# Norms refined two chunks at a time, weight loads moved behind sends, rows fetched ahead of the last group

## The chip, the cores and the metric

The kernel runs on one core of a Trainium2 chip. The metric is the device time of one execution in microseconds. The kernel before took 1659.04 us, the median of 3 runs (1656.41 to 1661.37).

## What is computed

A layer of a transformer block, twice over, on x of 4 x 1024 tokens by 128 features:

```python
x = x + attn_a(layernorm(x))    # 16 heads of 8, causal; q, k, v, out with LoRA folded in
x = x + ffn(layernorm(x))       # 8 experts of 512, top 2, softmax gate
x = x + attn_b(layernorm(x))    # keys and values from a latent of 32, biases
x = x + ffn(layernorm(x))       # the same experts
```

`layernorm` subtracts the mean and divides by the square root of the variance plus 1e-5, over the 128 features. Attention is `softmax(q k^T / sqrt(8))` under a causal mask, times v, and an output product.

## The kernel before

Every stage is a block of its own: all engines meet at its end. One layer is `project`, `attention`, `close_attention`, `route`, `experts`. Tokens lie on the 128 partitions in 32 tiles; 4 tiles make a chunk of 512 tokens (N = 8 chunks).

**`project`** (blocks `pa` and `pb`) makes for each chunk: the norm of x (`Norm`), its transpose on TensorE (`turn`, L269, copied out by ScalarE, L274), the products with the weights (L489 to L507), and a split of q and k into three bf16 parts: ScalarE takes the first (L536/L538), VectorE the rest (L579), ScalarE the second (L545), GpSimd the third (L617). SyncE stores the parts to memory (L639), ten DMAs and 2.3 MB for a chunk, and before chunk 4's stores it issues group 0's loads (L349). Afterwards TensorE and VectorE begin the row maxima of group 0 (L424).

The norm has three pieces. `begin` on VectorE: four `bn_stats` (L207), four `bn_aggr` (L210), four small steps that give a first guess of 1/sqrt(v) (L215 to L223). `root` on GpSimd: three Newton steps, twelve 128x4 operations (L233 to L239), each waiting for the one before. `finish` on VectorE scales three of the chunk's tiles, and `help` on GpSimd the fourth (L249). The order on VectorE is `begin(c+2)`, `finish(c+1)`, then the rests of chunk c; on GpSimd `help(c+1)`, `root(c+2)`, then the third parts of chunk c.

In `pb` x has first to be completed (`Adder`): SyncE loads the two expert rows of each token (L295; 4 buffers, chunk c+4's load stands behind chunk c-1's stores), ScalarE scales the first (L303), GpSimd adds it (L310), VectorE adds the second (L317) as part of `begin`. ScalarE's scaling and GpSimd's add for chunk c+3 stand in their loops at chunk c, ahead of the gelu and of `help(c+1)`. There, `depth` (the buffers of parts) is 3 and 9 steps of the maxima are done in the block; in `pa` 4 and all of them.

**`attention`** (`aa`, `ab`) goes over 16 groups of 4 heads. TensorE makes scores (L934, L938), ScalarE their exponentials (L893), GpSimd masks the diagonal (L855), TensorE multiplies by v (L956); between these stand the row maxima of the next group, TensorE to VectorE (L373 to L403, L424). A group has 12 units in a fixed order (`BODY`). The maxima are turned on TensorE (L923), copied by ScalarE (L877), and sent by SyncE into the rows of q (`send`, L750, one for each half of a group); the scores of that half need them. SyncE's queue for group g is: send half 1, store the last output of group g-1 (L662), store the first output of g, send half 0 of g+1, load both halves of group g+2 (L349; group g+1's maxima steps wait on them at the start of g). `later` is a list of 13 weight loads (eleven small ones, then w1 and w2 of 2 MB each); they are issued at the start of `aa`, after the sends of group 0's first half and one group load. In `ab` it is empty.

The end: the softmax sums of sequences 0 to 2 are fetched back (`fetch_sums`, L668), inverted on VectorE (`invert`, L672), put to memory (`put_inverse`, L676), rows and spread inverses fetched (`fetch_rows`, L681; `fetch_inverse`, L687), and VectorE scales six chunks (L693). All of this is queued in the last group. `invert` stands on VectorE behind its last maxima.

**`close_attention`** (`oa`, `ob`) makes the output product (L1056), adds it to x (L1107), and norms, chunk by chunk; sequence 3's sums go the same way there.

Of the kernel before, what the change touches and what calls it, by code (L numbers as in the profile page):

```python
# [13 lines left out]
P = 128  # L14
D = 128
B = 4
# [162 lines left out]
NORM_STEPS = 12  # L179
# [3 lines left out]
class Norm:  # L183
# [3 lines left out]
    def __init__(self, nc, ctx, tag, x, xn, xnT, ident, one_and_half, banks):  # L187
# [6 lines left out]
        self.v, self.minus_half_v = sb("v", [P, 2, 4]), sb("minus_half_v", [P, 2, 4])  # L194
        self.bits = ctx.enter_context(nc.sbuf_tensor(f"{tag}_bits", [P, 2, 4], I32))
        self.w = sb("w", [P, 4])
        self.bank = [ctx.enter_context(nc.psum_tensor(f"{tag}_xT{i}", [P, CH], F32)) for i in range(banks)]
        self.steps, self.rooted, self.xn_ready, self.xn_pool = (sem("norm_steps"), sem("rooted"), sem("xn_ready"),
                                                                 sem("xn_pool"))
        self.turned, self.copied = sem("turned"), sem("copied")  # L200
        self.sems = [self.steps, self.rooted, self.xn_ready, self.xn_pool, self.turned, self.copied]

    def begin(self, dve, c, between=lambda i: None):

        nc, tiles, here = self.nc, range(4 * c, 4 * c + 4), slice(4 * c, 4 * c + 4)
        for t in tiles:
            nc.vector.bn_stats(self.stats[:, t, :], self.x[:, t, :]).then_inc(self.steps, 1)  # L207
        dve.wait_ge(self.steps, NORM_STEPS * c + 4)
        for t in tiles:
            nc.vector.bn_aggr(self.mv[:, t, :], self.stats[:, t, :]).then_inc(self.steps, 1)  # L210
        between(0)
        dve.wait_ge(self.steps, NORM_STEPS * c + 8)

        v, bits, y = self.v[:, c % 2, :], self.bits[:, c % 2, :], self.rstd[:, here]
        nc.vector.tensor_scalar(v, self.mv[:, here, 1], EPS, None, ALU.add).then_inc(self.steps, 1)  # L215
        nc.vector.tensor_scalar(self.minus_half_v[:, c % 2, :], self.mv[:, here, 1], EPS, -0.5, ALU.add,
                                ALU.mult).then_inc(self.steps, 1)
        between(1)
        dve.wait_ge(self.steps, NORM_STEPS * c + 10)
        nc.vector.tensor_scalar(bits, v.bitcast(I32), 1, None, ALU.logical_shift_right).then_inc(self.steps, 1)  # L220
        between(2)
        dve.wait_ge(self.steps, NORM_STEPS * c + 11)
        nc.vector.tensor_scalar(y.bitcast(I32), bits, -1.0, float(0x5F3759DF), ALU.mult, ALU.add).then_inc(self.steps, 1)  # L223

    def root(self, pool, c):

        nc, y, w, mult = self.nc, self.rstd[:, 4 * c:4 * c + 4], self.w[:], ALU.mult
        pool.wait_ge(self.steps, NORM_STEPS * (c + 1))
        for i in range(NEWTON):
            done = ROOT_STEPS * c + 4 * i  # L230
# [4 lines left out]
            nc.gpsimd.tensor_tensor(w, w, self.minus_half_v[:, c % 2, :], mult).then_inc(self.rooted, 1)  # L235
            pool.wait_ge(self.rooted, done + 2)
            nc.gpsimd.tensor_tensor(w, w, self.one_and_half[:], ALU.add).then_inc(self.rooted, 1)
            pool.wait_ge(self.rooted, done + 3)
            nc.gpsimd.tensor_tensor(y, y, w, mult).then_inc(self.rooted, 1)  # L239

    def finish(self, dve, c):

        dve.wait_ge(self.rooted, ROOT_STEPS * (c + 1))
        self.scale(self.nc.vector, c, range(4 - POOL_TILES), self.xn_ready)
# [7 lines left out]
    def help(self, pool, c):  # L252

        pool.wait_ge(self.rooted, ROOT_STEPS * (c + 1))
        self.scale(self.nc.gpsimd, c, range(4 - POOL_TILES, 4), self.xn_pool)
# [177 lines left out]
def project(nc, tag, x, xn, xnT, ident, one_and_half, x_in, results, v_sb, k, loaded, wq, wk,  # L433
# [5 lines left out]
    with ExitStack() as ctx:  # L439
# [9 lines left out]
        norm = Norm(nc, ctx, tag, x, xn, xnT, ident, one_and_half, banks=1)  # L449
# [151 lines left out]
        def _(pool):  # L601
# [94 lines left out]
def attention(nc, tag, v_sb, results, k, loaded, later, later_in, spent, x, bo, steps):  # L696
# [3 lines left out]

    SCALE = float(HD) ** -0.5
# [6 lines left out]
    with ExitStack() as ctx:  # L708
# [35 lines left out]
        def _(sp):  # L744
# [14 lines left out]
            for dst, src in later:  # L759
                sp.dma_start(dst, src).then_inc(later_in, 16)  # L760
# [12 lines left out]
            def step_and_load(g, par, first):  # L773
                step(g, par, first, False)
# [256 lines left out]
def close_attention(nc, tag, results, x, xn, xnT, xn_dram, wo, router, top, at, ident, one_and_half):  # L1031

    N = TILES // 4
    with ExitStack() as ctx:
# [5 lines left out]
        norm = Norm(nc, ctx, tag, x, xn, xnT, ident, one_and_half, banks=2)  # L1040
# [436 lines left out]
def hybrid_block(nc, a, out):  # L1477

    with ExitStack() as ctx:
# [7 lines left out]
        one_and_half = sb("one_and_half", [P, 4])  # L1487
# [200 lines left out]
```

## Time and profile before

| what | us |
|---|---|
| median of 3 runs | 1659.04 |
| the profiled execution | 1653.24 |
| its span | 1651.5 |
| TensorE, VectorE, ScalarE, GpSimd busy | 1369.8, 1093.5, 866.6, 706.2 |
| projection a, from its first statistics to its last maxima | 15 to 103 |
| attention a | 105 to 542 |
| projection b, from its first add to the next block | 823 to 917 |
| attention b | 917 to 1351 |

A row of a timeline gives start, length, engine (SPq and ACTq are the queues of DMAs that SyncE and ScalarE issue), line, operation, output and inputs, how many instructions were merged, and in brackets the idle time ahead of it and what ended that. PE is TensorE, DVE VectorE, ACT ScalarE, POOL GpSimd. The granted clock is a share of 2.4 GHz.

### The profile page before, as it was taken

To read this page: it belongs to the slowest core of one execution; us is meant where nothing else is said; L and a number is where in the kernel's file an instruction comes from. 1 tells how busy PE (TensorE), PEld (TensorE's weight loads), DVE (VectorE), ACT (ScalarE), POOL (GpSimd) and SP (SyncE) were. 2 spreads that over 40 slices of the span, in tenths; PEclk is the share of its full clock that TensorE was granted. 3 is DMA by queue.
4 is the path that set the end of the run, shared out by engine and by line. 5 is a ranking of instruction groups with operands and counts; after the bars stand their busy time and mean duration, and the time that the engine had idled before them with its cause. 6 is when DMAs were issued, how large, how long until landed. Compare 5 with 4: busy or idle time off the path is not lost. (4 is left out here: it accounts for less than half of the span.)

```text
span 1651.5 us, 40328 instructions
## 1 busy us (share of the span) xinstructions
PE 1369.8 (83%) x12204; PEld 755.3 (46%) x12205; DVE 1093.5 (66%) x2445; ACT 866.6 (52%) x1382; POOL 706.2 (43%) x1348
## 2 busy tenths in 40 slices
PE   3658999999998657989566899999999967699982
PEld 2323334334342637878523243433433326488771
DVE  5757898989983872222176798899989837522223
ACT  2416777777777013333244377777777741233333
POOL 6611223222232526777575122322323325377774
PEclk9758999999999558999868699999999985599996
DMA  4952222222224201111359222221222142011116
GB/s 125 316 189 105 73 66 66 68 65 71 69 63 105 68 20 44 51 49 52 78 178 316 88 73 69 64 73 59 77 63 69 43 110 76 14 51 52 50 51 166
DMA packets 146064, 143.87 MB, mean 87 GB/s; under 512 B 21136, under 2 KB 130896, under 8 KB 145744
## 3 DMA queue, kind: packets, MB, share of 16 engines
q1 hardware_dynamic: 134576, 122.71, 24.0%
q0 software_dynamic: 9216, 18.89, 3.9%
q10 hardware_dynamic: 2208, 1.51, 0.3%
q8 instruction: 29, 0.48, 0.1%
q14 instruction: 35, 0.29, 0.1%
HBM read 71.47 MB, written 70.78 MB: 86 GB/s over the span
## 5 line engine op out<-in xcount | busy, mean ns | idle before, releaser
L424 DVE TENSOR_REDUCE ways<-ab_ring 128x2 f32<-128x512 f32 (+2 forms) x558 | 351.6, 685 | 43.5 <-PE ab_ring L373 25.4
L424 DVE TENSOR_REDUCE ways<-aa_ring 128x2 f32<-128x512 f32 (+2 forms) x540 | 340.6, 685 | 57.9 <-PE aa_ring L373 33.2
L893 ACT ACTIVATE aa_prob<-aa_st 128x1024 f32<-128x1024 f32 (+3 forms) x384 | 294.8, 808 | 84.9 <-PE aa_st L938 80.3
L893 ACT ACTIVATE ab_prob<-ab_st 128x1024 f32<-128x1024 f32 (+3 forms) x384 | 294.8, 808 | 80.7 <-PE ab_st L938 76.0
L855 POOL TENSOR_SCALAR_AFFINE_SELECT aa_prob<-aa_prob 128x512 f32<-128x512 f32 x128 | 81.2, 634 | 306.2 <-ACT aa_prob L893 306.2
L855 POOL TENSOR_SCALAR_AFFINE_SELECT ab_prob<-ab_prob 128x512 f32<-128x512 f32 x128 | 81.2, 634 | 280.2 <-ACT ab_prob L893 280.2
L956 PE MATMUL aa_pv<-aa_prob,v 128*32 128x512 f32 (+3 forms) x1536 | 159.0, 503 | 1.4 <-POOL aa_prob L855 0.9
L956 PE MATMUL ab_pv<-ab_prob,v 128*32 128x512 f32 (+3 forms) x1536 | 158.5, 501 | 1.4 <-POOL ab_prob L855 0.9
L934 PE MATMUL aa_st<-qL,kL 48*128 48x512 bf16 (+3 forms) x768 | 133.9, 333 | 19.9 <-DMA qS<-aa_mrow 13.5
L934 PE MATMUL ab_st<-qL,kL 48*128 48x512 bf16 (+3 forms) x768 | 133.7, 331 | 6.4 <-ACT ab_mrow L877 4.1
L938 PE MATMUL aa_st<-qS,kS 48*128 48x512 bf16 (+3 forms) x768 | 132.4, 329 | 0.0
L938 PE MATMUL ab_st<-qS,kS 48*128 48x512 bf16 (+3 forms) x768 | 132.0, 327 | 0.0
L1403 DVE TENSOR_SCALAR eb_w1e<-w 128x512 f32 x72 | 31.2, 434 | 110.7 <-PE eb_h L1363 109.1
L1403 DVE TENSOR_SCALAR ea_w1e<-w 128x512 f32 x72 | 31.0, 430 | 110.6 <-PE ea_h L1363 108.3
L1418 ACT ACTIVATE ea_hs<-ea_h 128x512 f32<-128x512 f32 x72 | 43.0, 597 | 94.6 <-PE ea_h L1363 94.6
L1418 ACT ACTIVATE eb_hs<-eb_h 128x512 f32<-128x512 f32 x72 | 43.0, 597 | 94.3 <-PE eb_h L1363 94.3
L1332 POOL DMA_INDIRECT ea_xg<-xn_rows,take x72 | 71.3, 990 | 30.5 <-issue 21.6
L1332 POOL DMA_INDIRECT eb_xg<-xn_rows,take x72 | 70.8, 984 | 30.4 <-issue 21.6
L1363 PE MATMUL eb_h<-eb_xT,eb_w1e 128*128 128x128 f32 x576 | 82.5, 287 | 0.0
L1372 PE MATMUL ea_y<-w,ea_hs 128*128 x576 | 82.2, 286 | 0.0
L1372 PE MATMUL eb_y<-w,eb_hs 128*128 x576 | 82.2, 286 | 0.0
L1337 POOL DMA_INDIRECT expert_rows<-eb_yo,give x72 | 71.1, 987 | 25.8 <-issue 19.8
(342 smaller groups left out, 2451.7 us busy)
## 6 DMA issues: line engine op xcount, KB each, us to landing
qL<-qL_parts SPq DMA_DIRECT2D x124, 96.0 KB
kL<-kL_parts SPq DMA_DIRECT2D x124, 96.0 KB
attention_rows<-aa_oT SPq DMA_DIRECT2D x32, 256.0 KB, 2.0
attention_rows<-ab_oT SPq DMA_DIRECT2D x32, 256.0 KB, 2.1
qS<-qS_parts SPq DMA_DIRECT2D x124, 48.0 KB
kS<-kS_parts SPq DMA_DIRECT2D x124, 48.0 KB
w<-in_w SPq DMA_DIRECT2D x2, 2048.0 KB, 12.2
xnT<-attention_rows SPq DMA_DIRECT2D x8, 512.0 KB, 6.6
```

The source lines that it names most:

```text
L424: self.nc.vector.tensor_reduce(dst, src, AX.X, ALU.max).then_inc(free, 1)
L855: nc.gpsimd.affine_select(out=diag, in_=diag, compare_op=ALU.is_ge, fill=fill, base=0, pattern=[[0, HG], [1, P]], channel_multiplier=-1).t ...
L893: nc.scalar.activation(prob[u % PBUF][:, ROWG * x:ROWG * (x + 1), 0:n], st[bank][:, :, 0:n], ACT.Exp, scale=SCALE).then_inc(st_free, 1)
L934: nc.tensor.matmul(st[bank][:, r, 0:n], kL[par][rows, s, keys], qL[par][rows, c, s, queries], start=True, stop=False, skip_group_check=True)
L938: last = nc.tensor.matmul(st[bank][:, r, 0:n], kS[par][rows, s, keys], qS[par][rows, c, s, queries], start=False, stop=True, skip_group_ch ...
L956: made = nc.tensor.matmul(pv[VW * h:VW * (h + 1), off:off + n], v[par][:, j, h, :], prob[w % PBUF][:, h, 0:n], start=(j == 0), stop=True, ...
L1332: pool.indirect_dma_start(xg[t % UNROLL][:], None, xn_dram, bass.IndirectOffsetOnAxis(take[:, t:t + 1], 0)).then_inc(gathered[t % UNROLL], 16)
L1337: pool.indirect_dma_start(y_dram, bass.IndirectOffsetOnAxis(give[:, t:t + 1], 0), yo[t % UNROLL][:], None).then_inc(put[t % UNROLL], 16)
L1363: last = nc.tensor.matmul(h_bank[r % 2][:, f * P:(f + 1) * P], w1e[r % 2][:, f * P:(f + 1) * P], xT[r % 2][:], start=True, stop=True)
L1372: last = nc.tensor.matmul(y_bank[r % 2][:, 0:D], hs[r % 2][:, f, :], w2[:, bass.ds(e, 1), f, :], start=(f == 0), stop=(f == FC - 1))
L1403: nc.vector.tensor_scalar(w1e[r % 2][:], w1[:, bass.ds(e, 1), :].rearrange("p e f -> p (e f)"), 1.0, None, ALU.mult).then_inc(w1_ready, 1)
L1418: nc.scalar.activation(hs[r % 2][:].rearrange("p f s -> p (f s)"), h_bank[r % 2][:], ACT.Gelu).then_inc(h_ready, 1)
```

## The change

`Norm` takes a `span`: 2 in both projections, 1 in `close_attention`. With 2, `begin`, `root` and their tensors cover two chunks (8 tiles, 8 columns); `finish` and `help` stay by chunk. `begin` for the next two chunks stands at even chunks on VectorE. In `pb` it includes the second adds of both. GpSimd's root stands at even chunks.

In `attention`, SyncE issues the small weights in group 0 between the send of half 1 and the store of the first output, w1 behind all of group 0's sends, w2 behind those of group 13. The sums and rows are fetched ahead of the last group's steps; the inverses are put and fetched inside it, behind its send.

```diff
-    def begin(self, dve, c, between=lambda i: None):
-        nc, tiles, here = self.nc, range(4 * c, 4 * c + 4), slice(4 * c, 4 * c + 4)
+    def begin(self, dve, m):
+        nc, n = self.nc, self.n          # n = 4 * span
+        tiles, here, done = range(n * m, n * (m + 1)), slice(n * m, n * (m + 1)), (2 * n + 4) * m
...
-    def root(self, pool, c):
-        nc, y, w, mult = self.nc, self.rstd[:, 4 * c:4 * c + 4], self.w[:], ALU.mult
-        pool.wait_ge(self.steps, NORM_STEPS * (c + 1))
+    def root(self, pool, m):
+        nc, n, w, mult = self.nc, self.n, self.w[:], ALU.mult
+        y = self.rstd[:, n * m:n * (m + 1)]
+        pool.wait_ge(self.steps, (2 * n + 4) * (m + 1))
...
     def finish(self, dve, c):
-        dve.wait_ge(self.rooted, ROOT_STEPS * (c + 1))
+        dve.wait_ge(self.rooted, ROOT_STEPS * (c // self.span + 1))
...
-            def begin(c):
+            def begin(m):
                 if adder is None:
-                    if c % 2 == 0:
-                        dve.wait_ge(x_in[c // 2], 16)
+                    dve.wait_ge(x_in[m], 16)
                 else:
-                    for i in range(4):
-                        adder.add_second(dve, c, i)
-                    dve.wait_ge(adder.added, 4 * (c + 1))
-                norm.begin(dve, c)
+                    for c in (2 * m, 2 * m + 1):
+                        for i in range(4):
+                            adder.add_second(dve, c, i)
+                    dve.wait_ge(adder.added, 8 * (m + 1))
+                norm.begin(dve, m)
             begin(0)
-            begin(1)
             norm.finish(dve, 0)
             for c in range(N):
-                if c + 2 < N:
-                    begin(c + 2)
+                if c % 2 == 0 and c + 2 < N:
+                    begin(c // 2 + 1)
...
             norm.help(pool, 0)
-            norm.root(pool, 1)
...
-                if n % 2 == 0 and c + 2 < N:
-                    norm.root(pool, c + 2)
+                if n % 4 == 0 and c + 2 < N:
+                    norm.root(pool, c // 2 + 1)
...
             send(0, 0)
             load(1, 1, 1)
-            for dst, src in later:
-                sp.dma_start(dst, src).then_inc(later_in, 16)
+            def fetch(items):
+                for dst, src in items:
+                    sp.dma_start(dst, src).then_inc(later_in, 16)
...
-            def step_and_load(g, par, first):
-                step(g, par, first, False)
+            def step_and_load(g, par, first, small=(), large=()):
+                step(g, par, first, False, lambda: fetch(small))
+                fetch(large)
...
-            def sums():
+            def rescale():
                 for b in range(B - 1):
-                    results.fetch_sums(sp, b)
+                    results.put_inverse(sp, b)
+                for b in range(B - 1):
+                    results.fetch_inverse(sp, b, B - 1)
-            step_and_load(0, 0, True)
+            step_and_load(0, 0, True, later[:-2], later[-2:-1])
...
-            step_and_load(GROUPS - 3, 1, False)
+            step_and_load(GROUPS - 3, 1, False, (), later[-1:])
             step(GROUPS - 2, 0, False, False)
-            step(GROUPS - 1, 1, False, True, sums)
             for b in range(B - 1):
-                results.put_inverse(sp, b)
+                results.fetch_sums(sp, b)
             for b in range(B - 1):
                 results.fetch_rows(sp, b)
-                results.fetch_inverse(sp, b, B - 1)
+            step(GROUPS - 1, 1, False, True, rescale)
```

## Rows read from the trace of the kernel before

**Rows 1.** Stretches: length; busy PE, PEld, DVE, ACT, POOL; granted clock; DMA share; GB/s.
```profile
119.60:129.80 10.20, 0.02 (x2) 0.00 (x0) 1.29 (x2) 0.00 (x0) 1.06 (x5) 0.61 0.94 389
129.80:135.00 5.20, 5.15 (x30) 1.48 (x32) 1.29 (x2) 2.42 (x3) 0.00 (x0) 0.50 0.04 16
...
67.00:96.00 29.00, 20.84 (x73) 6.61 (x73) 20.51 (x33) 4.27 (x8) 4.53 (x4) 0.56 1.00 338
...
886.00:915.00 29.00, 20.71 (x91) 8.80 (x90) 18.78 (x33) 9.90 (x16) 9.91 (x19) 0.79 1.00 340
```

**Rows 2.** Timeline of SyncE and TensorE, start of attention a, groups 0 and 1.
```profile
117.45 1.51 SPq L750 DMA_DIRECT2D qS<-aa_mrow  x2
...
119.23 0.39 PE L373 MATMUL aa_ring<-kL,qL 48*128 48x512 bf16 x2
...
129.85 0.61 PE L934 MATMUL aa_st<-qL,kL 48*128 48x512 bf16 x2 [10.22 <-DMA qS<-aa_mrow]
...
134.79 0.64 PE L934 MATMUL aa_st<-qL,kL 48*128 48x512 bf16 x2
...
157.90 0.38 PE L934 MATMUL aa_st<-qL,kL 48*128 48x512 bf16 x2
...
160.61 0.38 PE L934 MATMUL aa_st<-qL,kL 48*128 48x512 bf16 x2
```

**Rows 3.** Timeline of SyncE and TensorE, end of group 13 and start of group 14.
```profile
471.88 1.48 SPq L750 DMA_DIRECT2D qS<-aa_mrow  x2
...
482.98 0.39 PE L934 MATMUL aa_st<-qL,kL 48*128 48x512 bf16 x2
```

**Rows 4.** Timeline of SyncE, VectorE, TensorE, end of attention a.
```profile
522.27 0.55 SPq L681 DMA_DIRECT2D xnT<-attention_rows  x1
...
535.48 0.34 SPq L662 DMA_DIRECT2D attention_rows<-aa_oT  x1
...
538.33 3.70 DVE L693 TENSOR_TENSOR xnT<-xnT,xn 128x512 f32<-128x512 f32 x6 [18.01 <-DMA xn<-attention_sums]
...
542.35 5.46 PE L1056 MATMUL oa_o<-wA_o,xnT 128*128 128x128 f32 x24 [7.57 <-PEq L708]
```

**Rows 5.** Timeline of TensorE, end of attention b.
```profile
1350.70 4.49 PE L1056 MATMUL ob_o<-b_wo,xnT 128*128 128x128 f32 x24 [7.19 <-PEq L708]
```

**Rows 6.** Timeline of GpSimd and VectorE, projection a.
```profile
49.91 2.27 POOL L617 TENSOR_TENSOR pa_parts<-pa_rest,pa_parts 128x512 bf16<-128x512 f32 x2
...
102.88 0.25 DVE L430 TENSOR_REDUCE mx<-ways 128x16 f32<-128x96 f32 x1
```

**Rows 7.** Timeline of VectorE, GpSimd, SyncE and ScalarE, projection b.
```profile
825.70 0.87 DVE L207 BATCH_NORM_STATS2 pb_stats<-x 128x6 f32<-128x128 f32 x4
...
857.22 0.75 DVE L579 SCALAR_TENSOR_TENSOR pb_rest<-pb_qk,b_bq,pb_parts 128x512 f32<-128x512 f32 x1 [2.83 <-ACT pb_parts L538]
...
829.27 0.24 POOL L233 TENSOR_TENSOR pb_w<-pb_rstd 128x4 f32<-128x4 f32 x1
...
832.67 0.86 POOL L249 TENSOR_SCALAR xn<-x,pb_mv,pb_rstd 128x128 f32<-128x128 f32 x1
...
836.85 1.26 POOL L310 TENSOR_TENSOR x<-x,pb_y 128x512 f32<-128x512 f32 x1
...
844.07 1.57 SPq L639 DMA_DIRECT2D qL_parts<-pb_parts  x3
...
850.40 1.15 SPq L295 DMA_DIRECT2D pb_y<-expert_rows  x2
...
863.96 1.57 SPq L639 DMA_DIRECT2D qL_parts<-pb_parts  x3
...
886.21 1.69 SPq L639 DMA_DIRECT2D qL_parts<-pb_parts  x3
...
854.76 1.28 ACT L303 ACTIVATE pb_y<-pb_y,gate 128x128 f32<-128x128 f32 x4 [4.54 <-DMA pb_y<-expert_rows]
...
874.93 1.28 ACT L303 ACTIVATE pb_y<-pb_y,gate 128x128 f32<-128x128 f32 x4 [4.61 <-DMA pb_y<-expert_rows]
```

More of the change, by code:

```diff
@@ L178, with __init__ @@
 POOL_TILES = 1
-NORM_STEPS = 12
 ROOT_STEPS = 4 * NEWTON
 class Norm:
-    def __init__(self, nc, ctx, tag, x, xn, xnT, ident, one_and_half, banks):
+    def __init__(self, nc, ctx, tag, x, xn, xnT, ident, one_and_half, banks, span):
         sb = lambda n, s: ctx.enter_context(nc.sbuf_tensor(f"{tag}_{n}", s, F32))
@@ L193, in __init__ @@
         self.rstd = sb("rstd", [P, TILES])
-        self.v, self.minus_half_v = sb("v", [P, 2, 4]), sb("minus_half_v", [P, 2, 4])
-        self.bits = ctx.enter_context(nc.sbuf_tensor(f"{tag}_bits", [P, 2, 4], I32))
-        self.w = sb("w", [P, 4])
+        self.span, self.n = span, 4 * span
+        self.v, self.minus_half_v = sb("v", [P, 2, self.n]), sb("minus_half_v", [P, 2, self.n])
+        self.bits = ctx.enter_context(nc.sbuf_tensor(f"{tag}_bits", [P, 2, self.n], I32))
+        self.w = sb("w", [P, self.n])
         self.bank = [ctx.enter_context(nc.psum_tensor(f"{tag}_xT{i}", [P, CH], F32)) for i in range(banks)]
@@ L201, in __init__ @@
         self.sems = [self.steps, self.rooted, self.xn_ready, self.xn_pool, self.turned, self.copied]
-    def begin(self, dve, c, between=lambda i: None):
-        nc, tiles, here = self.nc, range(4 * c, 4 * c + 4), slice(4 * c, 4 * c + 4)
+    def begin(self, dve, m):
+        nc, n = self.nc, self.n
+        tiles, here, done = range(n * m, n * (m + 1)), slice(n * m, n * (m + 1)), (2 * n + 4) * m
         for t in tiles:
             nc.vector.bn_stats(self.stats[:, t, :], self.x[:, t, :]).then_inc(self.steps, 1)
-        dve.wait_ge(self.steps, NORM_STEPS * c + 4)
+        dve.wait_ge(self.steps, done + n)
@@ L209, in begin @@
         for t in tiles:
             nc.vector.bn_aggr(self.mv[:, t, :], self.stats[:, t, :]).then_inc(self.steps, 1)
-        between(0)
-        dve.wait_ge(self.steps, NORM_STEPS * c + 8)
-        v, bits, y = self.v[:, c % 2, :], self.bits[:, c % 2, :], self.rstd[:, here]
+        dve.wait_ge(self.steps, done + 2 * n)
+        v, bits, y = self.v[:, m % 2, :], self.bits[:, m % 2, :], self.rstd[:, here]
         nc.vector.tensor_scalar(v, self.mv[:, here, 1], EPS, None, ALU.add).then_inc(self.steps, 1)
-        nc.vector.tensor_scalar(self.minus_half_v[:, c % 2, :], self.mv[:, here, 1], EPS, -0.5, ALU.add,
+        nc.vector.tensor_scalar(self.minus_half_v[:, m % 2, :], self.mv[:, here, 1], EPS, -0.5, ALU.add,
@@ L217, in begin @@
                                 ALU.mult).then_inc(self.steps, 1)
-        between(1)
-        dve.wait_ge(self.steps, NORM_STEPS * c + 10)
+        dve.wait_ge(self.steps, done + 2 * n + 2)
         nc.vector.tensor_scalar(bits, v.bitcast(I32), 1, None, ALU.logical_shift_right).then_inc(self.steps, 1)
-        between(2)
-        dve.wait_ge(self.steps, NORM_STEPS * c + 11)
+        dve.wait_ge(self.steps, done + 2 * n + 3)
         nc.vector.tensor_scalar(y.bitcast(I32), bits, -1.0, float(0x5F3759DF), ALU.mult, ALU.add).then_inc(self.steps, 1)
-    def root(self, pool, c):
-        nc, y, w, mult = self.nc, self.rstd[:, 4 * c:4 * c + 4], self.w[:], ALU.mult
-        pool.wait_ge(self.steps, NORM_STEPS * (c + 1))
+    def root(self, pool, m):
+        nc, n, w, mult = self.nc, self.n, self.w[:], ALU.mult
+        y = self.rstd[:, n * m:n * (m + 1)]
+        pool.wait_ge(self.steps, (2 * n + 4) * (m + 1))
@@ L229, in root @@
         for i in range(NEWTON):
-            done = ROOT_STEPS * c + 4 * i
+            done = ROOT_STEPS * m + 4 * i
             if done:
@@ L234, in root @@
             pool.wait_ge(self.rooted, done + 1)
-            nc.gpsimd.tensor_tensor(w, w, self.minus_half_v[:, c % 2, :], mult).then_inc(self.rooted, 1)
+            nc.gpsimd.tensor_tensor(w, w, self.minus_half_v[:, m % 2, :], mult).then_inc(self.rooted, 1)
             pool.wait_ge(self.rooted, done + 2)
-            nc.gpsimd.tensor_tensor(w, w, self.one_and_half[:], ALU.add).then_inc(self.rooted, 1)
+            nc.gpsimd.tensor_tensor(w, w, self.one_and_half[:, 0:n], ALU.add).then_inc(self.rooted, 1)
             pool.wait_ge(self.rooted, done + 3)
@@ L252, in help @@
     def help(self, pool, c):
-        pool.wait_ge(self.rooted, ROOT_STEPS * (c + 1))
+        pool.wait_ge(self.rooted, ROOT_STEPS * (c // self.span + 1))
         self.scale(self.nc.gpsimd, c, range(4 - POOL_TILES, 4), self.xn_pool)
@@ L448, in project @@
         gl = [sb(f"gl{i}", [64, CH], F32) for i in range(2)] if latent else None
-        norm = Norm(nc, ctx, tag, x, xn, xnT, ident, one_and_half, banks=1)
+        norm = Norm(nc, ctx, tag, x, xn, xnT, ident, one_and_half, banks=1, span=2)
         adder = Adder(nc, ctx, tag, x, *results, buffers=4) if results else None
@@ L1039, in close_attention @@
         logits = ctx.enter_context(nc.sbuf_tensor(f"{tag}_logits", [P, TILES, E_N], F32))
-        norm = Norm(nc, ctx, tag, x, xn, xnT, ident, one_and_half, banks=2)
+        norm = Norm(nc, ctx, tag, x, xn, xnT, ident, one_and_half, banks=2, span=1)
         made, added = sem("made"), sem("added")
@@ L1486, in hybrid_block @@
         place = sb("place", [P, 64], BF16)
-        one_and_half = sb("one_and_half", [P, 4])
+        one_and_half = sb("one_and_half", [P, 8])
         mask, mask_high = sb("mask", [P, 2, P], BF16), sb("mask_high", [P, 2, P], BF16)
```

## The prediction

> **What bounds the kernel now.** On the page, the 40 slices come first: stages with different limits follow each other, so no engine's share of the whole span says anything here, and the chain that ended last covers only the last 25 us. So I read each stage that the diff touches first in the view of stretches, then in the list of waits, and then engine by engine in the timeline, where the brackets give the idle time ahead of a piece and what ended it. The reader is to see five places.
>
> The first is the start of attention a. TensorE does nothing for 10.2 us while the DMA engines move 389 GB/s [rows 1]. SyncE had issued two 2 MB weight loads at 116.5, and the sends of the maxima (`qS<-aa_mrow`), which TensorE needs at 119.6, came out at 117.45 behind them; they landed at 129.85 [rows 2]. Afterwards TensorE runs at the lower of its two levels again (granted clock 0.50, 1.2 GHz, [rows 1]): one stretch of work, from a score pair to the same pair three steps on, takes 4.94 us (129.85 to 134.79), and the same stretch of the next group takes 2.71 us (157.90 to 160.61) [rows 2].
>
> The second and third are the ends of both attentions. TensorE ends at 534.78 and sits for 7.57 us until 542.35, because VectorE's six scalings of the context could begin only when the rows and inverses had landed, at 538.33; in layer b the same gap is 7.19 us [rows 4, 5].
>
> The fourth is projection a. From 37 to 62 us GpSimd is full: two third parts 2.27, one xn tile 0.85, twelve small steps 3.3, 6.28 us for a chunk [rows 6]. But SyncE's stores saturate the DMA engines at 338 GB/s from about 33 us on [rows 1], and after the last chunk VectorE takes maxima until 103.13 [rows 6]; attention a starts when that is done.
>
> The fifth is projection b, where the same stores (340 GB/s, [rows 1]) end the stage: the last is issued at 914.5 and the next block begins at 917.2. There each chunk's x needs expert rows that SyncE fetches between stores of earlier chunks. ScalarE waited 4.5 us for chunk 5's until 854.76 and 4.6 us for chunk 7's until 874.93 [rows 7].
>
> **Weights behind the sends (attention a).** Now the second send follows ScalarE's copy at 113.4 directly, is issued by 115 and, with nothing large ahead, lands by 117, before 119.6. The stall of 10.2 us goes. TensorE had just reached the high clock (0.39 for a 512-column pair at 119.23, against 0.64 [rows 2]), and without the pause it keeps it: 4.94 minus 2.71, and 0.2 for the following stretch, another 2.4 us. Bounds: 10.2 (the clock falls anyway) and 13.0. I take 12.6. The Trainium skill, "TensorE: Matmul & The Clock Gate", What's actually happening, agrees that activity releases the throttle, but advises not to fit a model to cold matmuls; by that advice the 2.4 here and the two terms of 1.0 below fall out of the sum, which would end 4.4 us higher.
>
> The eleven small fetches now sit between the second send and the store of the first half's output: 5.4 us of SyncE (0.45 each, as at 111 to 116.5), 115 to 120.4, while that output is copied at about 122. Cost 0; the cover is 2 us.
>
> **Where the weights land now.** w1 is issued after group 0's last send and w2 after group 13's, and each stands ahead of the two halves of a load. In group 13 the send goes out at 471.88, so w2 at 473.4; load half 0 is issued behind it, and group 14 needs that at 482.98 [rows 3]. At 389 GB/s a 2 MB load takes 5.4 us, with 1.3 us to start about 480.1; the 0.58 MB of the half load behind it takes 1.7 to 2.5 us, so 482 to 482.6. That just fits; group 0 has the same distances. I take 0.5 us for both together, bounds 0 and 3. The Trainium skill, "DMA: Bandwidth & Descriptors", Where 436 GB/s comes from, puts loads from HBM at about 358 GB/s for a core: by it w2 would take 5.9 us and the load come 0.5 us later, at the edge of a stall, and the sum would rise by about 1 us. The row shows 389, so the row is used.
>
> **Rows ahead of the last group.** The sums and rows (three fetches each, now issued at 499 to 503) move into group 14, where SyncE issues nothing else until the next send; they land by about 510, and the next send is due only at 511.9. VectorE takes the reciprocals (2.55 us) as soon as it has group 15's maxima, at 510. The inverses go out after group 15's send at 513.6, come back by about 527 (the old tail moved rows and inverses, 3 MB, from 522.3 to 538.33, so half of that takes 8 us, and the put ahead of it 2), and six scalings of 0.62 end at 531, inside the group: nothing of VectorE's waits on it there. SyncE waits in between about 2 us for the puts to land; behind it stands the output store of half 0, which is due only at 520.4. What is late next is the last output copy and its store, issued 535.48 to 535.82 [rows 4]. TensorE starts 0.33 us after the block's last instruction (542.03 to 542.35), so at 536.15: a gain of 6.2. In b, 7.19 minus the same 1.37 that is left, 5.8. TensorE is idle for 1.4 us instead of 7, so I let its first eight products run at the high clock, 1.0 us sooner for VectorE, which sets the pace from there. Bounds with and without the clock: 6.2 to 7.6 and 5.8 to 7.3. I take 7.2 and 6.8.
>
> **Norms for two chunks, projection a.** One pass takes 8 statistics, 8 aggregates and 4 small steps; that is about 3.1 us instead of 1.97 (four more of each add 0.8 and 0.3). The first root starts 1.15 us later, and so do the first store and, since the DMA engines are full, all stores: they end near 99. A root over 8 columns: 128x4 takes 0.20 and the nearest larger row, 128x16, 0.22, so 0.205 and 3.35 us; bounds 0.20 and double. Of eight roots of 3.3 us four vanish, but each of the four left stands where it stood, ahead of the third parts of an even chunk. Followed by chunk, the turns of chunks 1 and 2 come 1.15 later, of 3 and 4 level, of 5 and 6 some 1.4 sooner (then TensorE, ScalarE and VectorE set the pace), of 7 2.1 sooner, and so do the maxima: 101 instead of 103.13, still after the stores. Minus 2.1, bounds minus 3.5 and plus 1.2.
>
> **Projection b.** Here the pass adds a wait. `begin` now needs x of both chunks of a pair, and VectorE stands in it with the rest of the current chunk behind it.
> - Chunks 0 and 1: statistics of both are done at 831.1, so the root (829.27 before) starts 1.9 later [rows 7].
> - Chunk 0's turn: `begin(1)` needs chunk 3's first add, which GpSimd did at 836.85; now at 838.75 to 840.0. Then second adds 1.2, pass 3.1, root 3.4 (829.27 to 832.67): 848.0. The third part waits behind the root, so the first store goes from 844.07 to 849.2, +5.15.
> - Chunk 2: chunk 5's rows are fetched after chunk 0's stores, 850.40 to 855.55, so they land at 859.9. Then ScalarE 1.3, first add 1.3, second adds 1.2, pass 3.1, root 3.4, third part 1.2: chunk 2's store at 871.6, was 863.96, +7.6. Before, this chunk did not need chunk 5's sum on VectorE at all.
> - Chunk 4: chunk 7's rows land 7.65 later, 882.6; the same chain gives 894.3 for its store, was 886.21: +8.1.
> - From there to the end the DMA engines are full [rows 1], so the last store and the next block come 8.2 us later. The maxima, +10 on a start of 900.2, end at 925.2, level with that.
>
> Bounds: +4 (only the first shift stays) and +12 (chunk 4's lateness adds to the tail). I take +8.2.
>
> **Sum.** -2.1 -12.6 +0.5 -7.2 +8.2 -6.8 = -20.0 us. The profiled execution took 1653.24 (span 1651.5), so 1633.2. It lies 5.8 under the median shown (1659.04); a median of the changed kernel is then 1639.0. A difference under 0.3%, 5 us, is about what cannot be told from none here.
>
> **Rivals.**
> - *Projection b does not slip.* VectorE's late rest would be hidden as ScalarE already waits for the same rows. For: before, the rest of chunk 2 stood 2.8 us idle. Against: second adds, pass and root come in series after the rows. 1639 minus 8: 1631.
> - *The old stall stays.* If the send waits on the group load ahead of it (0.58 MB) rather than on the weights, 12.6 come back: 1651.6. Against: 389 GB/s through the whole gap.
> - *The weights or the wider root cost more.* Each weight load holds back the next group by 2 to 3 us, or a root over 8 columns takes twice 3.35 (the change then saves nothing on GpSimd): 1644 to 1648.
> - *Slower.* In projection b the three late pairs add up in series, with nothing of it behind the stores: 3 x 10.7 us (chunk 2's rest at 867.9, was 857.22 [rows 7]), and TensorE, idle in each, does three chunks at the low clock that it did at the high one, up to 4 us each (some 5 us of matmuls a chunk, times 0.64 over 0.39): 44, less 28.2, 1675. It decides once that stage is over 33 us longer. Against: the stores hide whatever is under their 6.9 us a chunk.
>
> **Chances.** Forecast 0.60 (1639), b not slipping 0.17 (1631), costlier weights or roots 0.14 (1647), the old stall 0.05 (1652), slower 0.03 (1675), and 0.01 for the gains just cancelled. The term bounds alone give 1632 to 1653; the range 1630 to 1650 leaves out the stall, the slower case and the outer ends. Faster by over 0.3%: 0.93; within: 0.03; slower: 0.04.
>
> **What would show it.** Start of a: no wait of `aa_st` for `qS<-aa_mrow` over 4 us, and group 0 at the high clock from 117 on. Groups 1 and 14: a short wait of `aa_st` or `aa_ring` for a load, at most 1 us. Ends: reciprocals inside group 15's first units, scalings before the last products, 1.4 us idle ahead of `oa_o` and `ob_o`. Projection b: VectorE idle for `x L310` at chunks 0, 2 and 4, the first store 5 us and the last 8 us later relative to the stage's start. Wrong, if b's stage is not longer, or if an end still waits for the inverses.

## The result, and the profile after

The changed kernel took 1641.99 us, the median of 4 runs (1638.63 to 1647.97), against 1658.53 for the kernel before beside it; the ratio is 0.9906, 95% interval 0.9879 to 0.9933. The forecast was 1639.0. The profiled execution was the slowest of the four, 1647.97 us (span 1646.2), and the profiled one of before, 1653.24, was faster than all four runs shown of it. So the two traces differ by 5.3 us where the medians differ by 16.5, and the stages have to be compared one at a time. A turn below is TensorE's transpose of the maxima; each group of the attention makes two, and a row names the group in whose units the turn stands.

| stage, profiled executions | before | after | change | forecast |
|---|---|---|---|---|
| start to attention a's first turn (L923, now L926) | 105.13 | 101.12 | -4.0 | -2.1 |
| to the second turn after it (group 0's sends) | 32.47 | 20.20 | -12.3 | -12.6 |
| group 1's turn after that | 15.39 | 18.79 | +3.4 | +0.5 with the next |
| group 14's turn, after group 13's | 15.39 | 19.22 | +3.8 | |
| group 15's turn to `oa_o` | 31.16 | 23.62 | -7.5 | -7.2 |
| `oa_o` to projection b's first GpSimd add | 280.89 | 281.44 | +0.6 | 0 |
| projection b, first add to the next block's first GpSimd instruction | 93.91 | 111.23 | +17.3 | +8.2 |
| from there to group 15's turn | 402.84 | 402.48 | -0.4 | 0 |
| group 15's turn to `ob_o` | 30.71 | 25.34 | -5.4 | -6.8 |
| `ob_o` to the close's first add | 280.98 | 279.87 | -1.1 | 0 |

The stretches of the changed kernel (length; busy PE, PEld, DVE, ACT, POOL; clock; DMA share; GB/s), attention a's start first, then projection b's chunks 5 and 6:

```profile
109.40:121.32 11.92, 11.89 (x110) 5.47 (x110) 8.35 (x15) 7.75 (x11) 3.09 (x8) 0.74 0.21 55
121.32:131.00 9.68, 9.56 (x107) 3.61 (x107) 8.84 (x15) 7.12 (x12) 1.27 (x2) 1.00 0.66 237
131.00:140.11 9.11, 7.27 (x68) 2.05 (x62) 5.41 (x9) 4.43 (x6) 2.75 (x7) 0.81 0.50 112
...
880.14:898.96 18.82, 17.45 (x37) 7.90 (x36) 5.15 (x9) 7.38 (x12) 5.31 (x5) 0.50 0.75 258
```

Where TensorE stood for 10.2 us before [rows 1], it is now busy for 11.89 of 11.92 us and then at the high clock. But in the third line it has lost 1.8 us and its clock falls to 0.81 in the mean. The timelines of SyncE and TensorE say why:

```profile
109.40 1.48 SPq L750 DMA_DIRECT2D qS<-aa_mrow  x2
...
121.32 0.24 PE L926 MATMUL aa_st<-ident_bf,aa_cut 128*48 128x128 bf16 x1
...
123.44 0.42 SPq L761 DMA_DIRECT2D w<-in_w  x1
125.21 0.34 SPq L349 DMA_DIRECT2D qL<-qL_parts  x1
...
134.97 0.39 PE L937 MATMUL aa_st<-qL,kL 48*128 48x512 bf16 x2 [1.81 <-DMA kS<-kS_parts]
...
136.22 1.51 PE L959 MATMUL aa_pv<-aa_prob,v 128*32 128x384 f32 x8
...
163.28 0.85 PE L959 MATMUL aa_pv<-aa_prob,v 128*32 128x384 f32 x8
...
525.80 5.46 PE L1059 MATMUL oa_o<-wA_o,xnT 128*128 128x128 f32 x24 [1.60 <-PEq L708]
...
1346.29 3.13 PE L1059 MATMUL ob_o<-b_wo,xnT 128*128 128x128 f32 x24 [1.55 <-PEq L708]
```

The send goes out at 109.40 and nothing waits for it. w1 goes out at 123.44, half a load behind it, and TensorE waits 1.81 us for that load; the eight 128x384 products with v at 136.22 then take 1.51 us, and eight such products at the high clock (163.28) take 0.85. Group 14 shows the same with 2.23 us:

```profile
472.48 0.39 PE L937 MATMUL aa_st<-qL,kL 48*128 48x512 bf16 x2 [2.23 <-DMA kS<-kS_parts]
```

At both ends of attention 1.6 us of idle time are left [rows 4, 5], and in a the output products run at the lower clock all the same: 5.46 for 24, as before, 3.13 in b.

### The profile page after: what moved, and what is told of

Its sections match the earlier page's. It is cut to its first block and busy times, and to the rows that moved or that the text cites. A ratio compares the mean times of both kernels' runs of the same rounds, so it can differ in the third digit from the quotient of the medians.

```text
span 1646.2 us, 40190 instructions
## 1 busy us (share of the span) xinstructions
PE 1370.6 (83%) x12202; PEld 752.9 (46%) x12205; DVE 1085.9 (66%) x2413; ACT 866.6 (53%) x1382; POOL 689.3 (42%) x1252
## 3 DMA queue, kind: packets, MB, share of 16 engines
q10 hardware_dynamic: 2208, 1.51, 0.3%
## 5 line engine op out<-in xcount | busy, mean ns | idle before, releaser
L1366 PE MATMUL ea_h<-ea_xT,ea_w1e 128*128 128x128 f32 x576 | 82.2, 286 | 0.0
```

The source lines that it names most:

```text
L1366: last = nc.tensor.matmul(h_bank[r % 2][:, f * P:(f + 1) * P], w1e[r % 2][:, f * P:(f + 1) * P], xT[r % 2][:], start=True, stop=True)
```

## Experiments

Ten edited kernels and both unedited ones ran, in three sets. A ratio is to the kernel before in the same set; its 95% interval reaches 4 to 6 us to either side, so small steps are read from stages. The sets have different medians of the kernel before (1655.7, 1654.1 and 1659.8 us), so across sets the ratios are the better guide.

### The changed kernel again

> The changed kernel once more, unedited, as the yardstick for the three runs beside it: 1642 us (1638 to 1648). In the first profile of it projection b lasted 111.2 us from its first second add to the next block's first GpSimd instruction (93.9 before the change), of which TensorE's low clock in chunks 5 to 7 looks like a part. If that clock is a matter of chance and not of the change's waits, a second profile should show this stage at 102 to 105 us with chunks 5 to 7 at the high clock; if the waits of the pair bring it, the stage is 109 to 113 us again and the granted clock 0.5 from chunk 5 on.

Measured 1638.93 us (1636.03 to 1647.47), ratio 0.9900 [0.9874, 0.9926]. Projection b lasted 102.4 us in this profile. TensorE in it, timeline:

```profile
874.28 1.97 PE L489 MATMUL pb_l<-xnT,b_wkd 128*64 128x512 f32 x2 [0.69 <-ACT xnT L274]
876.18 2.08 PE L501 MATMUL pb_qk<-xnT,b_wq 128*128 128x512 f32 x2
878.19 1.29 PE L498 MATMUL pb_qk<-pb_gl,b_wku 64*128 64x512 f32 x2
879.32 1.05 PE L507 MATMUL pb_v<-b_wku,pb_gl 64*128 64x128 f32 x8
...
881.64 1.07 PE L489 MATMUL pb_l<-xnT,b_wkd 128*64 128x512 f32 x2 [0.69 <-ACT xnT L274]
...
886.99 1.07 PE L489 MATMUL pb_l<-xnT,b_wkd 128*64 128x512 f32 x2 [0.69 <-ACT xnT L274]
```

The clock rises in the middle of chunk 5 and a chunk then takes 5.35 us (881.64 to 886.99). In the first profile of the same kernel it stayed low to the end:

```profile
875.41 1.97 PE L489 MATMUL pb_l<-xnT,b_wkd 128*64 128x512 f32 x2 [0.69 <-ACT xnT L274]
...
884.82 1.97 PE L489 MATMUL pb_l<-xnT,b_wkd 128*64 128x512 f32 x2 [0.69 <-ACT xnT L274]
...
894.23 1.97 PE L489 MATMUL pb_l<-xnT,b_wkd 128*64 128x512 f32 x2 [0.69 <-ACT xnT L274]
```

Here a chunk takes 9.41 us, TensorE is busy 93% of the time and becomes the bound (stores alone take 6.9). The chance theory holds for the kernel's two profiles: of the 17.3 us of the table, 8.8 are a difference between two executions of one kernel, and the granted clock is what the traces show to differ. It is not a difference between the sets alone either: the kernel with the weights behind both halves (below) has the same projection b, ran in the same set as this second profile, and shows 109.8.

### The kernel before again

No edit.

> The kernel before, unedited, for a second profile of its projection b. Theory (the 93.9 us of its first profile were a good draw of TensorE's clock, which was 1.00 in its chunks 6 and 7, since three kernels with the same single-chunk norms showed 100.0, 101.8 and 104.1 us): 98 to 104 us. Rival (something of the changed attention a leaves projection b slower): 93 to 95 us again.

One run, 1660.8 us. Projection b lasted 102.8 us, 8.9 more than in the first profile of the same kernel. The stretch of its chunks 5 and 6 (columns as above):

```profile
881.00:901.00 20.00, 18.43 (x40) 8.47 (x40) 10.47 (x29) 7.54 (x13) 9.20 (x22) 0.50 0.86 280
```

So the low clock there comes without the change too, and the 93.9 us on which the forecast was built were a good draw, the lowest of the six profiles here with single chunks and late rows (93.9, 96.8, 100.0, 101.8, 102.8, 104.1).

### Single chunks in projection b

Where the span is 1, `begin` and `root` stand in the order of before.

```diff
-        norm = Norm(nc, ctx, tag, x, xn, xnT, ident, one_and_half, banks=1, span=2)
+        norm = Norm(nc, ctx, tag, x, xn, xnT, ident, one_and_half, banks=1, span=span)
...
-                    LATE_STEP)
+                    LATE_STEP, span=1)
```

> Norms for two chunks at once stay in projection a; projection b takes them chunk by chunk again, the attentions are as changed. Theory (the pair's pass waits for both chunks' expert rows and holds up the chunk's rest behind it): projection b goes back to 93 to 95 us from 111.2, every store 5 to 12 us sooner against the stage's start, and the kernel comes to 1625 to 1632 us, 10 to 17 less than the changed kernel beside it. Rival (the stage is longer since attention a left TensorE, the queues or the expert rows in another state): it stays at 105 us or more and the kernel at 1638 to 1645.

Measured 1633.73 us, ratio 0.9855 [0.9827, 0.9883], 5.2 below the changed kernel beside it. That is between the theory's 1625 to 1632 and the rival's 1638 to 1645. The profiled execution was the longest of the five (1642.34), with the low clock in chunks 5 to 7: the stage took 104.1 us where the theory had 93 to 95. The stores moved as the theory said. The first store came 22.9 us after the stage's start (26.0 and 26.4 with pairs), chunk 2's 42.6 (47.9, 48.3), chunk 4's 64.9 (70.2, 71.1). The pair costs 3 us at the first store and 5 to 6 from chunk 2 on.

### Only the attentions' orders

As in the run before, and in projection a:

```diff
-                    wA["q"][:], wA["k"][:], wA["v"][:], None, None, None, None, spent, 4, len(STEPS))
+                    wA["q"][:], wA["k"][:], wA["v"][:], None, None, None, None, spent, 4, len(STEPS), span=1)
```

> Only the attention's new orders stay (weights behind the sends, rows fetched ahead of the last group); both projections take their norms chunk by chunk as before. Theory: projection a gives its first turn at 105 us against 101.3 in five profiles with the wide norms, so 3.5 to 4 us are lost there, and projection b wins the 5 us that its own return to single chunks won in the run before (1633.7 against 1638.9): 1636 to 1640 us, 2 to 5 above the kernel with wide norms in projection a alone. Rival (projection a's 4 us come from the start of the DMA traffic or by chance, not from the norms): first turn at 101 to 102, and 1632 to 1635 us.

Measured 1636.18 us, ratio 0.9876 [0.9847, 0.9905], at the lower end of the theory's 1636 to 1640. Attention a's first turn came at 103.69, between the theory's 105 and the rival's 101 to 102. The three profiles with narrow norms in projection a show 105.13, 103.22 and 103.69; the eleven with wide ones 100.20 to 101.45, mean 100.8. Wide norms are worth 3.2 us there.

### Which part of the pair costs: the wait, or the wide pass

In projection b, VectorE takes the adds and single-chunk passes of both chunks of a pair at the even chunk; GpSimd's roots stay narrow. The guesses get four slots (not shown below). The base, against which the cut of the edit stands, is `e_best` below (wide norms in projection a alone, weights between the halves of a load); in projection b its `span` is 1.

```diff
-                if c % span == 0 and c + 2 < N:
-                    begin((c + 2) // span)
+                if c % 2 == 0 and c + 2 < N:
+                    for m in range((c + 2) // span, (c + 4) // span):
+                        begin(m)
```

> The best version so far (wide norms in projection a alone, weight loads between the halves of a load, 1631.5 us) with one thing of the pair put back in projection b: VectorE takes the second adds and the single-chunk passes of chunks c+2 and c+3 one after the other at every even chunk c, so it waits for both chunks' expert rows; the roots of GpSimd stay narrow and where they were. Theory (the wait for the second chunk's rows is what the pair costs in projection b): 1636 to 1638 us, VectorE idle for x for 3 to 7 us at chunks 0, 2 and 4. Rival (the cost is the wide pass and the wide root in series ahead of the third parts): 1630 to 1633 us in spite of such waits.

Measured 1630.02 us, ratio 0.9828 [0.9798, 0.9859]; its base had 0.9848 [0.9818, 0.9878]. The waits for x are there, 4.11 and 4.09 us at chunks 2 and 4, and the kernel is no slower than its base. The time is the rival's. But the edit takes back three things at once, the pass over eight tiles, the wide root and the late start of the first root, and the timelines have to part them. GpSimd's first root in the changed kernel (second profile, whose stage starts at 805.97):

```profile
814.98 0.20 POOL L233 TENSOR_TENSOR pb_w<-pb_rstd 128x8 f32<-128x8 f32 x1 [3.54 <-DVE pb_rstd L222]
```

and in this kernel, whose stage starts at 799.52:

```profile
805.04 0.23 POOL L233 TENSOR_TENSOR pb_w<-pb_rstd 128x4 f32<-128x4 f32 x1 [0.70 <-DVE pb_rstd L222]
```

With the pair the first root waits for the statistics of two chunks: it starts 8.6 to 9.2 us after the stage's start in the six profiles with pairs, and 5.5 to 6.2 in the eight with single passes. GpSimd and ScalarE at chunk 2 in the changed kernel (second profile):

```profile
845.50 0.90 POOL L249 TENSOR_SCALAR xn<-x,pb_mv,pb_rstd 128x128 f32<-128x128 f32 x1
849.85 0.22 POOL L233 TENSOR_TENSOR pb_w<-pb_rstd 128x8 f32<-128x8 f32 x1 [3.45 <-DVE pb_rstd L222]
...
852.23 1.14 ACT L545 ACTIVATE pb_parts<-pb_rest 128x512 bf16<-128x512 f32 x2
852.96 0.20 POOL L239 TENSOR_TENSOR pb_rstd<-pb_rstd,pb_w 128x8 f32<-128x8 f32 x1
853.12 2.27 POOL L616 TENSOR_TENSOR pb_parts<-pb_rest,pb_parts 128x512 bf16<-128x512 f32 x2
```

and the same place in this kernel:

```profile
835.50 0.91 POOL L249 TENSOR_SCALAR xn<-x,pb_mv,pb_rstd 128x128 f32<-128x128 f32 x1
836.38 0.19 POOL L233 TENSOR_TENSOR pb_w<-pb_rstd 128x4 f32<-128x4 f32 x1
...
839.43 0.20 POOL L239 TENSOR_TENSOR pb_rstd<-pb_rstd,pb_w 128x4 f32<-128x4 f32 x1
841.20 1.14 ACT L545 ACTIVATE pb_parts<-pb_rest 128x512 bf16<-128x512 f32 x2
841.90 1.18 POOL L622 TENSOR_TENSOR pb_parts<-pb_rest,pb_parts 128x512 bf16<-128x512 f32 x1 [2.27 <-ACT pb_parts L545]
```

With the wide pass, GpSimd stands 3.45 us until VectorE has the guess of all eight tiles. With single passes chunk 4's guess was ready (at 831.4) before chunk 5's rows had landed, so the root follows `help` at once and is over 2.3 us before the third part is due. The wide root is hardly in the third part's way, though: the third part starts 0.9 us after ScalarE's second part does, against 0.7 here. What is late is ScalarE's part itself, behind VectorE's pass. From GpSimd's first add of chunk 5 to the third part of chunk 2 it is 8.9 us in the four profiles with pairs and no other edit in this stage, 7.65 here and 6.7 with single chunks; from chunk 7's add to chunk 4's third part it is 8.9, 7.6 and 6.4 to 6.7. The first profile of the changed kernel has this third part 46.7 us after the stage's start and the kernel with single chunks in projection b 41.4. Of these 5.3 us, 3.1 are there already at the first root, and come back through chunk 5's rows, which are fetched behind chunk 0's stores; 1.2 are the pass and root over eight tiles; 1.0 is VectorE's wait.

### Expert rows one chunk earlier, with pairs

```diff
-        adder = Adder(nc, ctx, tag, x, *results, buffers=4) if results else None
+        adder = Adder(nc, ctx, tag, x, *results, buffers=5, fifth=k['both']) if results else None
...
-                if adder and c + 3 < N:
-                    adder.scale(act, c + 3)
+                if adder and c == 0:
+                    adder.scale(act, 3)
+                if adder and c + 4 < N:
+                    adder.scale(act, c + 4)
```

GpSimd's `add_first` moves in the same way; the fifth buffer lies in the tile of the sums and inverses, which the stage does not use.

> Norms for two chunks at once in both projections as changed, but in projection b each chunk's expert rows are fetched one chunk earlier (a fifth buffer), scaled by ScalarE and added by GpSimd one chunk earlier (c+4 in place of c+3). Theory (late rows and a late first add are the cause, the wider pass costs little by itself): VectorE's waits for x at chunks 0, 2 and 4 shrink from 3.4, 5.7 and 6.7 us to under 2, projection b lasts 94 to 99 us and the kernel takes 1627 to 1634. Rival (the pass of 3.1 and the root of 3.3 us in series ahead of the rest are the cost themselves): projection b stays at 103 to 111 us and the kernel at 1636 to 1643.

Measured 1634.42 us, ratio 0.9866 [0.9841, 0.9892], 4.5 below the changed kernel. VectorE's waits for x at chunks 2 and 4 are gone (3.40 at chunk 0 is left), but the stage took 101.3 us, between the two theories, and most of its stores came about as late (chunk 0's at 27.6 against 26.4, chunk 2's 46.0 against 48.3, chunk 7's 91.8 against 92.3); its first root is as late as with the other pairs. From 823 to 863 the clock was 0.50 to 0.61. Attention a, which the edit does not touch, took 420.5 us from its first turn to `oa_o` against 423.6. So the kernel gained, but its one profile does not say that the rows did it.

### TensorE kept busy in projection b

```diff
+                if latent and c % 2 == 0 and c + 1 < N:
+                    for _ in range(8):
+                        nc.tensor.matmul(ring[0][:], k["ident_bf"][:], k["count_steps"][:].rearrange(
+                            "p a b -> p (a b)")[:, 0:CH], start=True, stop=True)
                 if c + 1 < N:
                     norm.turn(pe, c + 1)
```

> The changed kernel, and in projection b eight 512-column bf16 products into an unused bank (their result is read by nothing) ahead of the turn of every odd chunk, where TensorE waits 3.4 to 6.7 us for the pair's norms. Theory (TensorE's clock, which falls in these waits, is what makes the stage 111 us in one profile and 102 in another: a chunk is 9.4 us of TensorE work at the low clock and 5.4 at the high one): the granted clock is above 0.9 over most of chunks 3 to 7, the stage lasts 98 to 103 us and the kernel takes 1631 to 1637. Rival (the clock stays low whatever TensorE does in the waits): 0.5 over chunks 5 to 7, each of the four insertions costs up to 3.4 us, stage 111 to 118 us, kernel 1642 to 1652.

Measured 1642.46 us, ratio 0.9908 [0.9877, 0.9939], 3.5 above the changed kernel by medians and 1.3 by ratios, which does not separate them. The profile stands between the theories. The clock was 1.00 at 836 to 846, 856 to 866 and 886 to 896, and chunks 5 to 7 ran at 5.4 to 7 us each. But the first eight products ran at the low clock (3.19 us) in the way of chunk 1's turn, and the first store came 3.2 us later than without them, 29.6 against 26.4; the stage took 106.3. A filler can hold the clock and still not pay.

### The weight loads in two other places

Behind both halves of the load (the diff), and between them (the added line stands behind `load(g + 2, par, 0)`):

```diff
-                fetch(large)
...
                 load(g + 2, par, 1)
+                fetch(large)
```

> The two 2 MB weight loads are issued behind both halves of the same step's load rather than ahead of them. Theory (each weight load ahead of a half load delayed the next group's maxima, and TensorE lost its high clock in the pause): the turns of groups 1 and 14 come 15.4 us after the ones before them in place of 18.8 and 19.2, no wait for kS over 0.5 us there, and the kernel takes 1633 to 1636 us, 7 less than the changed kernel beside it. Rival (the weights then delay the next send or output store instead, or the fetches of sums and rows in group 14): the groups stay over 18 us or the end of attention a comes later, and the kernel takes 1640 to 1646.

> The changed kernel with each 2 MB weight load issued between the two halves of the step's load. Ahead of both, it held up half 0 (TensorE waited 1.8 and 2.2 us for kS, then ran at the low clock for a while); behind both, it held up the next send (2.2 and 1.8 us for qS). Theory: between them it is issued at about 129, lands by 136, half 1 by 138.5 and the next send finds the queue empty, so the turns of groups 1, 2, 14 and 15 stand 15.4 and 10.2 us after those ahead of them with no wait over 0.5 us; 1632 to 1635 us, 5 to 7 below the changed kernel (1638.9 on this footing). Rival (2 MB take their 5 to 6 us from something wherever they stand): a wait of 1.5 to 2.5 us for half 1 or for the send, and 1637 to 1641.

Behind: 1637.92 us, ratio 0.9876 [0.9852, 0.9900], and the rival was right in the profile: groups 1 and 14 have their 15.4 us back, but the next send waits. Timeline of TensorE, group 2, of that kernel:

```profile
144.27 0.39 PE L937 MATMUL aa_st<-qL,kL 48*128 48x512 bf16 x2 [2.25 <-DMA qS<-aa_mrow]
```

and the turns after are 12.5 and 13.6 us away instead of 10.2. Its time lies between the theory's and the rival's. Between: 1638.2 us, ratio 0.9887 [0.9858, 0.9916]. The mechanism was the theory's: the turns stand at 15.39 and 10.34, 15.39 and 10.20, with no such wait. The time was the rival's; its runs scatter from 1632 to 1642, and projection b took 105.4 us in the profile. The stage itself does: from attention a's first turn to `oa_o` it is 419.6 us, and 418.2, 417.4 and 417.2 in the three later kernels that have this place and the new ends; with the weights ahead of both halves it is 424.7, 423.6, 424.0, 424.8, 424.6 and once 420.5. That is 5.6 us between the means. Behind both halves it is 423.3: nothing is won there.

### Together

Wide norms in projection a alone, weights between the halves.

> Wide norms in projection a, single chunks in projection b, weight loads between the halves of a load. Theory (the parts add up): 1633.7 with single chunks in projection b, less 4 to 7 for the weights: 1627 to 1630 us. Rival (what is saved early changes only TensorE's clock later and is given back): 1632 to 1636.

Measured 1631.5 us (1627.72 to 1634.16), ratio 0.9848 [0.9818, 0.9878]. That lies between the theory's 1627 to 1630 and the rival's 1632 to 1636 and decides neither.

Then `e_best` with the early expert rows as well, and `e_best` with the ends of the attentions undone:

```diff
+            def sums():
+                for b in range(B - 1):
+                    results.fetch_sums(sp, b)
+
+            step(GROUPS - 1, 1, False, True, sums)
             for b in range(B - 1):
-                results.fetch_sums(sp, b)
+                results.put_inverse(sp, b)
             for b in range(B - 1):
                 results.fetch_rows(sp, b)
-            step(GROUPS - 1, 1, False, True, rescale)
+                results.fetch_inverse(sp, b, B - 1)
```

> The best version so far with the expert rows of projection b fetched, scaled and first added one chunk earlier (a fifth buffer). Theory (with single chunks VectorE never waits for x after the first, and the stage is then set by TensorE's clock and by the stores): no gain, 1630 to 1633 us. Rival (late rows still cost, as ScalarE's waits for them show): 1624 to 1629 us.

> The best version so far, with the ends of both attentions as before the change (sums fetched in the last group, then inverses and rows one after the other behind it). Theory: TensorE is idle for 7.4 us again ahead of the output projection in both layers (1.6 and 1.5 us now), and 1.0 to 1.3 us of low clock come back in each: 1643 to 1645 us. Rival (part of what the early rows win is given back, as their traffic delays the last group's loads or stores): 1638 to 1642 us.

Early rows: 1623.33 us, ratio 0.9785 [0.9755, 0.9816], its six runs within 1622.03 and 1624.33. It is the fastest kernel here, and the theory of no gain falls. Its base showed ScalarE waiting 4.25 and 3.88 us for the rows of chunks 5 and 7; now it waits 4.56 for chunk 6's and not for 5's or 7's. GpSimd's add waits 3.30 us behind that (2.90 and 3.12 in the base), and VectorE waits for no x after the first chunk's in either. But projection b shows 95.6 us against 93.9 to 104.1, mean 99.9, in the six profiles with single chunks and late rows, so the one profile accounts for some 4 of the 8 us and lies within the spread; whether the low clock comes less often, as the small scatter may say, was not measured.

Old ends: 1643.06 us, ratio 0.9902 [0.9867, 0.9936]; in the theory's 1643 to 1645 and 13.0 above the kernel with paired waits beside it, which has the new ends. The stages agree: from group 15's turn to the output products it is 30.0 and 30.2 us in the two layers, against 23.6 and 23.6. TensorE's timeline:

```profile
523.97 4.45 PE L1069 MATMUL oa_o<-wA_o,xnT 128*128 128x128 f32 x24 [7.99 <-PEq L713]
```

## Why the forecast came out as it did

The median was forecast 3 us too low. That it came so close is in part luck, as misses of either sign partly cancel. Point by point, by its own steps:

- **The stall at attention a's start, -12.6.** Measured -12.3 in the first profiles and -12.5 in the second ones (32.29 against 19.78). The send was late behind the weights, and the clock term was real. The 10.2 alone, which the Trainium skill's advice against fitting cold matmuls ("TensorE: Matmul & The Clock Gate", What's actually happening) would have left, falls short of it by 2.1.
- **Weights ahead of the loads, +0.5.** The mis-sized term: +7.2 in the first profile, some +6.6 over six profiles, outside its bounds of 0 to 3. w1 issued at 123.44 and the half load behind it kept TensorE until 134.97, 11.5 us, where the working had 8.6 to 9.2. 389 GB/s had been read in a stretch with weights alone; with the half load the changed kernel shows 322 GB/s over 127 to 133. At 358 GB/s, which the Trainium skill gives ("DMA: Bandwidth & Descriptors", Where 436 GB/s comes from), the prediction's estimate would have been 1 us higher: the right direction, and far from 7. The working also had no clock term: behind a wait of 1.8 us TensorE ran at the low clock for two products of v. The rival for costlier weights had the wait. Its price of 2 to 3 us a load gives 1642.5 to 1644.5 with the other terms as they stood, not the 1644 to 1648 that it names, so the median of 1641.99 lies nearer to it than to the forecast, while the 1638.93 of the second set lies on the forecast: the time alone does not choose, and the waits do, for the rival on this term.
- **Ends of the attentions, -7.2 and -6.8.** Measured -7.5 and -5.4 between the first profiles, and -6.5 and -6.3 between the means of the eleven profiles with the new ends and the three with the old. The moved fetches land as forecast: reciprocals at 500.66, scalings at 517.25. In a the clock gain came at another place than in the step (5.46 us for 24 products as before; a low-clock stretch of group 15 went instead).
- **Norms in projection a, -2.1.** -4.0 in the first profiles, -3.2 between the means. The first store was 0.6 later in the first profiles and 1.1 in the second ones, where the step had 1.15, and the root over eight columns took 3.3 us (0.20 for an operation). The gain of the later chunks was under-counted by about 1 us; which of them it came from was not traced.
- **Projection b, +8.2.** +17.3 between the first profiles, of which 9 are the clock. Four profiles with pairs and late rows (102.4 to 111.2, mean 107.2) and six with single chunks (93.9 to 104.1, mean 99.9) differ by 7.3, the medians by 5.2. The size was about right. The stores of chunks 0, 2 and 4, forecast 5.15, 7.6 and 8.1 later, came 3.7, 5.9 and 5.9 later in the means. The shares were wrong: the step had the first root 1.9 us late and put most of the rest on the wait for the second chunk's rows. The first root was 2.9 us late in the means, about half of chunk 2's delay; the pass and root over eight tiles added 1.2 and the wait 1.0. That the stores end the stage failed in executions with the low clock, where TensorE's 9.4 us a chunk are over the stores' 6.9.
- **The offset of 5.8 us** from the profiled execution to the median of before stood for this draw: projection b alone differs by 9 us between two executions of either kernel.

The signs of these misses partly cancel: +6.7 for the weights, -1.1 in projection a, +1.1 for the ends, and up to -3 in projection b by medians.

## What to carry to other kernels

A large load moved from ahead of one small urgent transfer is soon ahead of another: list what is due within its transfer time at each candidate place, and measure that stage rather than the whole. When two steps are merged to save instructions, ask what the other engine could begin after the first half alone; in projection b GpSimd's first root started 3 us later, and the stage lost more by that than it won by the four roots saved. The same merge gained 3.2 us in projection a. A likely reason is that x needs no expert rows there and the second half's input comes sooner; no run tested that. And before a term is read from a stage whose clock can fall either way, look at a second execution of the same kernel.

## What was not expected of the hardware

- TensorE stayed at the low clock (0.50, 1.2 GHz) for 18.8 us while busy for 17.45, and in the kernel before for 20 us while busy for 18.43. The Trainium skill ("TensorE: Matmul & The Clock Gate", What's actually happening) says that activity releases the throttle; in these stretches, of f32 products mostly, it did not, and in other executions of the same instructions it did (1.00 from 881 to 892 in the second profile). What tips it stays open.
- Two executions of one kernel differ by 9 us in this one stage, 0.5% of the kernel and as much as most of the single edits above; the granted clock is the difference that their traces show.
